# Fewer identity products in the run-in, and two changes of order in the steady loop of a mixer stage

**Profiler page.** The page is one execution under the profiler, slowest core; times in us unless marked ns, Lnnn a source line. Parts: engine busy times, 40 slices in busy tenths (PEclk is TensorE's granted clock), DMA queues, the critical chain, the costliest instruction groups (busy, mean ns, idle before and its releaser), DMA issues.

```text
span 1246.6 us, 24628 instructions
## 1 busy us (share of the span) xinstructions
PE 1110.1 (89%) x8916; PEld 803.1 (64%) x8916; DVE 921.1 (74%) x2232; ACT 757.9 (61%) x1488; POOL 665.6 (53%) x742
## 2 busy tenths in 40 slices
PE   5887988899889978997899989999989989899996
PEld 4666776667566756776566667666656566566664
DVE  5568878697878787776676775788888885766654
ACT  5575776658575766662666757464747553776662
POOL 2124555645555646676235566665666664166465
PEclk9998988889998999898999999999999999999998
DMA  9000000000000000000520200062515342224001
GB/s 294 1 1 2 2 1 1 1 2 1 2 2 1 1 2 1 2 2 1 156 99 2 89 2 1 2 118 51 103 35 102 52 93 81 74 76 128 17 18 51
DMA packets 98344, 52.05 MB, mean 42 GB/s; under 512 B 70884, under 2 KB 93544, under 8 KB 98000
## 3 DMA queue, kind: packets, MB, share of 16 engines
q1 hardware_dynamic: 97808, 49.89, 15.9%
q10 hardware_dynamic: 416, 0.59, 0.1%
HBM read 29.50 MB, written 4.19 MB: 27 GB/s over the span
## 4 chain that ended last, share of the span: by engine, by line
issue 16%; POOL 12%; PE 10%; POOLq 7%; DVE 4%; DVEq 1%; ACT 1%
PE ps L88 3%; PE ps L90 3%; PE ps L89 3%; POOL y L2036 2%; POOLq L2610 2%; POOLq L2617 2%; POOL m_y L2618 2%; POOL y L2022 1%; POOL X L2025 1%; POOL y L2019 1%; ACT y L1967 1%; POOL u L2050 1%; POOLq L2011 1%; DVE m_mn L2722 1%; POOLq L2635 1%
## 5 line engine op out<-in xcount | busy, mean ns | idle before, releaser
L88 PE MATMUL ps<-w,hp 128*128 128x256 f16 x768 | 210.7, 274 | 12.9 <-ACT m_y L2545 4.6
L89 PE MATMUL ps<-w,hp 128*128 128x256 f16 x768 | 210.8, 274 | 0.0
L90 PE MATMUL ps<-w,hp 128*128 128x256 f16 x768 | 210.7, 274 | 0.0
L2170 DVE TENSOR_TENSOR hp<-ps,hp 128x512 f16<-128x512 f32 x128 | 87.9, 688 | 74.4 <-ACT ps L1960 74.1
L1959 ACT ACTIVATE hp<-ps,b 128x512 f16<-128x512 f32 x128 | 89.2, 697 | 55.8 <-PE ps L90 54.1
L831 ACT ACTIVATE m_dbuf<-m_lw,m_cols 128x128 f32<-128x128 f32 x256 | 73.1, 372 | 60.3 <-PE m_lw L484 59.9
L88 PE MATMUL ps<-uf,w 128*128 128x512 f16 x256 | 97.1, 379 | 6.6 <-DVE uf L2145 3.1
L88 PEld LDWEIGHTS ps<-w,hp 128*128 128x128 f16 x768 | 75.6, 98 | 34.3 <-issue 8.0
L89 PE MATMUL ps<-uf,w 128*128 128x512 f16 x256 | 97.0, 379 | 0.0
L90 PE MATMUL ps<-uf,w 128*128 128x512 f16 x256 | 97.0, 379 | 0.0
L89 PEld LDWEIGHTS ps<-w,hp 128*128 128x128 f16 x768 | 75.6, 98 | 17.1
(11 more groups left out here) (408 smaller groups left out, 3507.4 us busy)
## 6 DMA issues: line engine op xcount, KB each, us to landing
s<-in_e_w SPq DMA_DIRECT2D x30, 512.0 KB, 4.1
out<-X SPq DMA_DIRECT2D x7, 512.0 KB, 2.9
X<-in_x SPq DMA_DIRECT2D x3, 1024.0 KB, 11.3
sb<-in_e_b SPq DMA_DIRECT2D x16, 128.0 KB, 5.9
X<-in_x SPq DMA_DIRECT2D x2, 512.0 KB, 7.4
m_sz<-in_blocks SPq DMA_DIRECT2D x1, 1024.0 KB, 8.2
s<-in_e_w SPq DMA_DIRECT2D x8, 128.0 KB, 2.6
m_sel<-in_sel SPq DMA_DIRECT2D x1, 768.0 KB
```

The lines of the kernel that those rows point to most:

```text
L88: pe.matmul(out, a[0], b[0], start=start, stop=False)
L89: pe.matmul(out, a[0], b[1], start=False, stop=False)
L90: return pe.matmul(out, a[1], b[0], start=False, stop=stop)
L2170: dve.tensor_tensor(hp[:, h % 2, 1, j, :], bank(i)[:, :], hp[:, h % 2, 0, j, :], ALU.subtract).then_inc(h_lo, 1)
```

**Starting point.**

- median of three runs: 1247.89 us (1244.17 to 1250.36)
- profiled execution, its own time: 1248.37 us
- profiled execution, span: 1246.6 us
- granted TensorE clock, mean of the span: 0.962
- busy, share of the span: PE 89%, PEld 64%, DVE 74%, ACT 61%, POOL 53%

**Computes.**

```python
up = xs @ W_up.T
x_m, z = up[..., :INNER], up[..., INNER:]
x_act = silu(conv_b + causal_conv4(x_m, conv_w))
q, k, v = blockwise(x_act, Wq), blockwise(x_act, Wk), blockwise(x_m, Wv)
ig, fg = gate_in @ W_i.T + b_i, gate_in @ W_f.T + b_f      # gate_in = [q, k, v]
lc = cumsum(log_sigmoid(fg))
logD = where(mask, lc[..., :, None] - lc[..., None, :] + ig[..., None, :], -inf)
m = max(logD, -1)
Cmat = einsum('bhid,bhjd->bhij', q, k / sqrt(DH)) * exp(logD - m)
norm = maximum(abs(Cmat.sum(-1)), exp(-m))
h = layernorm_per_head(einsum('bhij,bhjd->bhid', Cmat / norm, v))
out = ((h * norm_w + skip * x_act) * silu(z)) @ W_down.T
x = x + out        # then LayerNorm and a dense mixture of 8 experts, and a second layer
```

**Modification.** The second line that sets the two counts goes, so that the first line holds: 8 identity products in place of 20 ahead of the product `heads(0)`, and none in place of 12 ahead of `columns(0)`. In ACT's order the decays of a unit's fourth chunk come ahead of the gate weights of its last half chunk. In POOL's order the decayed queries of the next unit's first chunk come ahead of the token root; this concerns the units in which both are done (u = 2, 4 and 6).

```diff
-FILL_GATES, FILL_PARTS = 20, 12
...
                 if on:
+                    exp_decays(k + 3)
                     exp_weights(g + 7)
-                    exp_decays(k + 3)
...
+                if nxt and has_carry(k + 4):
+                    decayed_queries(k + 4)
                 if old and u < NU - 1:
                     token_root(2 * u - 1)
-                if nxt and has_carry(k + 4):
-                    decayed_queries(k + 4)
```

**After the run.** Change in run time: -0.58%.

The changed kernel takes 1239.34 us (median of 12 runs), the kernel before 1247.72 us (12 runs). The ratio is 0.9942 with a 95% interval of 0.9923 to 0.9961, which is 7.2 us less (4.9 to 9.6 us). Each trace is of one execution: 1248.37 us before, 1241.41 us after. Ratios are of fast runs; one run of all that follow was a slow one, 3246.89 us in the experiment that keeps TensorE busy.

The account below looks back on a forecast made before the run. The prediction took the mixer, where the change acts, to be bound by a chain crossing the engines, with TensorE in nearly every link. Its terms, 4 + 2 + 1 = 7 us, gave 1241 us, range 1234 to 1247 us.

Parts of the forecast that it names:

- 4 us for the run-in: Run-in: fewer identity products start the products behind both batches earlier, most of 5 us staying, less 1 us for a lower clock.
- 2 us for POOL's order: Near 262 us and two other places: TensorE waits for DVE's state update instead of POOL, 1.1 us at most each.
- 1 us for ACT's order: Mixer: the bank of the decays frees some 1.1 us sooner, against 5.3 us in two long waits; counted as 1 us.
- the 3.3 to 3.8 us predicted: Run-in, first batch: eight products end near 43.7 or 44.1 us instead of 47.46 us, a gain of 3.3 to 3.8 us.
- the 1 us taken off for a lower clock: Behind the run-in: a lower clock in what follows was to cost 1 us of the 5 us gained.
- the row ends: ACT's order: the row ends hold the product after the freed bank, a limit on the gain, still counted as 1 us.
- the later gate weights: ACT's order: the gate weights come later, but VectorE is not ready for them by then; no cost was counted.
- The way to a slower kernel: Gate rows to loop start: clock stays at 0.50, the run-in's 5 us are lost, 1254 us; slower by over 0.5% had 0.06.

**Why the sum came out right and its terms did not.**

The main cause of the gain is POOL's order: changed alone, it brought the kernel to 0.9938 (0.9912 to 0.9964) of the time before, 7.7 us; taken out of the whole change, it left 0.9975, so that 4.1 of the 7.2 us went with it (by the two intervals an estimate of some 1 to 7 us). The prediction was 1241 us in a range of 1234 to 1247; the time is 1239.34 us, and the forecast gain of 7 us stands against 7.2 us (4.9 to 9.6). Its terms were 4 us for the run-in, 2 us for POOL's order and 1 us for ACT's order.

- **POOL's order was put at 2 us; it measured 7.7 us alone (4.5 to 11.0) and 4.1 us as what the whole change lost without it.** The wait was sized rightly: at each of the two long waits TensorE idled 1.95 us for the decayed queries before, and 0.91 us for VectorE's state after; the third wait was 0.4 us. What was left out is the clock. Behind each of the two long waits 8 us had a mean granted clock of 0.57, and have 1.00 after the change. With POOL's order as before and seven identity products in each wait, so that the wait stayed and TensorE was busy in it, the clock was 1.00 there as well and the kernel took 0.998 (0.9965 to 0.9995) of the time: 2.5 us, though POOL's queries came no sooner. At the first of the two waits the trace gave 1.9 us for it. With the whole change but for POOL's order the clock happened to stay at 1.00 behind the first wait of 1.95 us, and the trace gave 1.9 us there too. The prediction thought of the clock in the run-in and in the way the kernel might become slower, and not here, though the product behind the wait took 0.68 us in its rows.
- **The run-in was put at 4 us; the fewer identity products alone measured 2.5 us (0.998, 0.9963 to 0.9997).** That interval, 0.4 to 4.6 us, does not rule out the 4. Against the trace before, the arithmetic held: the product behind the first batch came 3.84 us earlier, as against the 3.3 to 3.8 us predicted, and `columns(0)` 5.6 us; the eight products ended at 43.18 us, and the last 0.36 us TensorE waited for VectorE's row ends. Two steps were mis-sized. The twenty products' 6.36 us were read from an execution with half clock under them; in two of the four traces with the old run-in they took 4.73 us, so that there is 1.6 us less to gain. And the 1 us taken off for a lower clock was 1.5 to 2 us. TensorE idles 1.4 us ahead of the gate weights, as it did before, and now 0.94 us ahead of `columns(0)` too. Then the clock falls in 50 to 54 us (0.57 in the changed kernel, 0.50 with the fewer products alone; 1.00 with only the first batch cut), and the lead at the second time that VectorE multiplies the scores by the gate weights is 4.1 us and 2.6 us instead of 5.5 and 4.6 us at the first.
- **ACT's order was put at 1 us; alone it measured 1.0008 (0.9994 to 1.0022), no gain.** The bank, one of the PSUM buffers that TensorE's products take in turn, came free 1.04 us sooner near 370 us, as said. But the next product in TensorE's order waited for another bank, which VectorE frees when it has weighted the keys: that wait grew from 0.84 to 1.89 us there, and over the mixer the two kinds of wait went from 6.2 to 3.2 us and from 3.0 to 6.2 us. The prediction named the row ends as what holds the next product, and still counted a gain; here the next wait took the whole, and the term was zero. That the later gate weights would cost nothing fits the ratio.
- **The way to a slower kernel**, that without the identity products the clock falls around the gate rows and stays low through the start of the loop, came in its first half: the fall was there, and took 1.5 to 2 us of the lead, not all of it.

The errors were of opposite sign, and the sum was closer than its terms; that is luck. Measured alone, the three terms make 9.2 us (2.5, 7.7 and -1.0), against 7.2 us together; the intervals leave room for that.

The Trainium skill, page "TensorE: Matmul & The Clock Gate", section "Terms", puts the price of throttled time at that time multiplied by the share of clock that is missing. For 8 us at a mean of 0.57, which is 6.9 us at half clock, that makes an estimate of 3.4 us; the traces of this case show 1.9 us behind the first wait, and the measurement decides. Why it is less was not measured.

How much of POOL's gain is clock and how much the shorter wait is not settled to a microsecond. Its intervals are wide (4.5 to 11.0 us alone), and in its own profiled execution half clock elsewhere took back what the two places had given. That was no exception: in all four traces in which the clock held behind the first wait, the 1.9 to 3.1 us won there were gone by 355 us (in the whole change the lead went from 5.0 to 8.1 and back to 4.8 us). What the whole change won behind the second wait, 3.1 us, it kept. So no single trace adds up to POOL's gain; that it is the main cause rests on the timed runs. What the second batch of identity products is worth by itself was not settled either.

**What to carry to other kernels.**

A wait of TensorE is priced with the clock behind it: look at the granted clock of the microseconds after each long wait. Here a wait that shrank by 1 us brought 3 us at its place; but the lead can be lost to half clock further on, so the timed runs decide what stays. Filler products did well here where TensorE waited anyway: seven of them inside each of two waits of 1.95 us made the kernel 2.5 us faster (0.6 to 4.4), while twenty in front of a product whose inputs were ready held it back by 3.8 us in one trace, though with both batches cut the low clock came to the work behind. An operation whose inputs are ready is best tried ahead of one that still waits in the same engine's order: here POOL had idled 10.84 us for the inputs of the token root, with the decayed queries behind it. But a bank freed sooner was worth nothing where the next bank was late.

**What the runs showed that was not expected.**

The same code met different clocks in the run-in. In the run with ACT's order alone, whose run-in is that of the kernel before, the twenty products went at full clock:

```profile
40.84 4.73 PE L96 MATMUL m_av<-ident 128*128 128x128 f32 x40 [1.50 <-DVE m_wvx L1507]
...
56.01 0.69 DVE L1318 TENSOR_TENSOR m_pbuf<-m_sc,m_dbuf 128x512 f32<-128x512 f32 x1 [2.58 <-ACT m_dbuf L831]
```

They took 4.73 us instead of 6.36 us, and VectorE's first product of scores and gate weights (m_pbuf) came 1.9 us earlier than in the profile before, by no change of the code there; its granted clock from 41 to 44 us was 1.00, where it was 0.65 before. The Trainium skill, page "TensorE: Matmul & The Clock Gate", Part 1, section "What's actually happening", calls the point at which the clock changes at the start of a kernel variable from run to run; these two traces agree, 41 us into the kernel. A lead of 2 us in one trace is therefore no evidence here without the timed runs, and even those of the changed kernel spread from 1235.19 to 1247.62 us.
